# Experts' weights split two slots later, masks placed during the output projection, the identity's arrival on its own semaphore

## The edit

The identity's DMA signals ident_in instead of first_in; ScalarE and TensorE start on 16 of first_in (the first weights), TensorE waits for the identity ahead of the first transposes, VectorE ahead of its fp16 copy. ScalarE's high part of the experts' and the router's weights goes from between slots 1 and 2 to the end of slot 2, ahead of the SiLUs' place; VectorE's low part from the same place to slot 3, behind normalise. The six mask copies, three inside the maxima loop of slot 1 and three in that of slot 2, go behind normalise: two in slot 0 (q_rows and half of k_block), two in slot 1 (the other half and k_rows), two in slot 2 (q_block).

```diff
--- before.py
+++ after.py
@@ -243,6 +243,7 @@
         loaded, pool_const = sem("weights_loaded"), sem("pool_const")
         first_in, wo_in, experts_in = sem("first_in"), sem("wo_in"), sem("experts_in")
         zeroed, cleared, masked = {"A": sem("zeroedA")}, sem("cleared"), sem("masked")
+        ident_in = sem("ident_in")
         warm_written, ident_ready = sem("warm_written"), sem("ident_ready")
         w_hi_ready, w_split = sem("w_hi_ready"), sem("w_split")
         bias_scaled, v_bias_projected, out_bias_ready = (sem("bias_scaled"), sem("v_bias_projected"),
@@ -408,7 +409,7 @@
 
             load_input("A", 0)
             sp.dma_start(raw_b[:, 0:W_QB], weights[:, 0:W_QB]).then_inc(first_in, 16)
-            sp.dma_start(ident[:], c_ident).then_inc(first_in, 16)
+            sp.dma_start(ident[:], c_ident).then_inc(ident_in, 16)
             sp.dma_start(masks[:], c_masks).then_inc(loaded, 16)
             sp.dma_start(raw_b[:, W_QB:W_1], weights[:, W_QB:W_1]).then_inc(loaded, 16)
             sp.dma_start(bias[:], biases).then_inc(loaded, 16)
@@ -605,6 +606,8 @@
 
             def turn(a, n):
 
+                if (a, n) == ("A", 0):
+                    pe.wait_ge(ident_in, 16)
                 pe.wait_ge(normed[a], n + 1)
                 to = claim(side_bank, xt_ready[a], n + 1)
                 source = res["A"] if a == "A" else x2[:, n % 2]
@@ -830,7 +833,7 @@
                 experts(s, 3)
                 experts(s, 4)
 
-            pe.wait_ge(first_in, 32)
+            pe.wait_ge(first_in, 16)
             pe.wait_ge(w_split, 1)
             slot(-2)
             slot(-1)
@@ -996,6 +999,9 @@
                         silu(first, 2)
                     if piece == 3 or (piece == 4 and second is not None):
                         silu(first, 3)
+
+            def weight_hi(raw, first, last):
+                act.activation(w16[:, 0, first:last, :], raw, ACT.Copy, scale=W_SCALE).then_inc(w_hi_ready, 1)
 
             def slot(s):
                 u, v, w, after = unit(s), unit(s + 1), unit(s + 2), unit(s + 3)
@@ -1030,6 +1036,11 @@
                     maxima(*v)
                 if v in MAXIMA_BY_SCALAR:
                     send_maxima(*v)
+                if s == 2:
+                    act.wait_ge(experts_in, 48)
+                    act.activation(rw16[:, 0, :], rw[:], ACT.Copy, scale=W_SCALE).then_inc(w_hi_ready, 1)
+                if s == 2:
+                    weight_hi(raw_1, W_1, NW16)
                 silus(s, 0)
                 for i in (s + 1, s + 2):
                     if values_at(i) == s:
@@ -1041,10 +1052,7 @@
                 if any_experts and (unit(s + 1) or (u and u[0] == "B")):
                     load_table(ACT.Exp, 1)
 
-            def weight_hi(raw, first, last):
-                act.activation(w16[:, 0, first:last, :], raw, ACT.Copy, scale=W_SCALE).then_inc(w_hi_ready, 1)
-
-            act.wait_ge(first_in, 32)
+            act.wait_ge(first_in, 16)
             weight_hi(raw_b[:, W_QA:W_QB], W_QA, W_QB)
             input_hi("A", 0)
             slot(-2)
@@ -1052,11 +1060,7 @@
             weight_hi(raw_b[:, W_QB:W_1], W_QB, W_1)
             slot(-1)
             slot(0)
-            slot(1)
-            act.wait_ge(experts_in, 48)
-            weight_hi(raw_1, W_1, NW16)
-            act.activation(rw16[:, 0, :], rw[:], ACT.Copy, scale=W_SCALE).then_inc(w_hi_ready, 1)
-            for s in range(2, LAST_SLOT + 1):
+            for s in range(1, LAST_SLOT + 1):
                 slot(s)
 
 
@@ -1257,17 +1261,24 @@
                    .then_inc(masked, 1)
 
 
-            def masks_in(s, part):
+
+            def masks_in(s):
+                if s == 0:
+                    dve.wait_ge(scores_written["A"], 16)
+                    place_masks(q_rows["B"][0:S].rearrange("p c (b s) -> p (c b) s", s=S), 0)
+                if s in (0, 1):
+                    place_masks(k_block["B"][0:S, s].rearrange("p x (b s) -> p (x b) s", s=S), 1)
                 if s == 1:
-                    dve.wait_ge(scores_written["A"], 16)
-                    rows, blocks, kind = q_rows["B"], k_block["B"], 1
-                else:
                     dve.wait_ge(t_written["A"], 16)
-                    rows, blocks, kind = k_rows["B"], q_block["B"], 2
-                if part == 0:
-                    place_masks(rows[0:S].rearrange("p c (b s) -> p (c b) s", s=S), 0)
-                else:
-                    place_masks(blocks[0:S, part - 1].rearrange("p x (b s) -> p (x b) s", s=S), kind)
+                    place_masks(k_rows["B"][0:S].rearrange("p c (b s) -> p (c b) s", s=S), 0)
+                if s == 2:
+                    for x in range(2):
+                        place_masks(q_block["B"][0:S, x].rearrange("p x (b s) -> p (x b) s", s=S), 2)
+
+            def weight_lo(raw, first, last):
+                dve.scalar_tensor_tensor(out=w16[:, 1, first:last, :], in0=raw, scalar=W_SCALE,
+                                         in1=w16[:, 0, first:last, :], op0=ALU.mult, op1=ALU.subtract)\
+                   .then_inc(w_split, 1)
 
             def slot(s):
                 u, v, w = unit(s), unit(s + 1), unit(s + 2)
@@ -1286,8 +1297,6 @@
                         turned_lo(*before)
                     if t == 2 and w and w[0] == "B":
                         low_part(w, 1)
-                    if s in (1, 2) and t < 3:
-                        masks_in(s, t)
                     if t == 1 and finished is not None:
                         dve.wait_ge(expert_added, (E + 1) * finished + E + 1)
                         statistics(finished, "C", moe[:, finished % 2])
@@ -1297,6 +1306,12 @@
                     router_gates(before[1])
                 if u:
                     normalise(*u)
+                masks_in(s)
+                if s == 3:
+                    dve.wait_ge(w_hi_ready, 4)
+                    weight_lo(raw_1, W_1, NW16)
+                    dve.scalar_tensor_tensor(out=rw16[:, 1, :], in0=rw[:], scalar=W_SCALE, in1=rw16[:, 0, :],
+                                             op0=ALU.mult, op1=ALU.subtract).then_inc(w_split, 1)
                 add_experts(s, 1)
                 add_experts(s, 2)
                 if u:
@@ -1306,11 +1321,6 @@
                 add_experts(s, 3)
                 add_experts(s, 4)
 
-            def weight_lo(raw, first, last):
-                dve.scalar_tensor_tensor(out=w16[:, 1, first:last, :], in0=raw, scalar=W_SCALE,
-                                         in1=w16[:, 0, first:last, :], op0=ALU.mult, op1=ALU.subtract)\
-                   .then_inc(w_split, 1)
-
             def sum_out_bias():
                 dve.wait_ge(v_bias_projected, 1)
                 dve.tensor_tensor(out_bias[:, 0, :], place["out_bias"][:, 0:D], rows3[:, 0, :], ALU.add)\
@@ -1323,7 +1333,7 @@
             dve.wait_ge(in_hi["A"], 1)
             dve.tensor_tensor(xt16[:, 1, :], xt[:], xt16[:, 0, :], ALU.subtract).then_inc(in_split["A"], 1)
             slot(-2)
-            dve.wait_ge(first_in, 32)
+            dve.wait_ge(ident_in, 16)
             dve.tensor_copy(ident16[:], ident[:]).then_inc(ident_ready, 1)
             dve.wait_ge(loaded, 16 * 7)
             dve.tensor_scalar(bias_s[:], bias[:], W_SCALE, None, ALU.mult).then_inc(bias_scaled, 1)
@@ -1333,12 +1343,7 @@
             weight_lo(raw_b[:, W_QB:W_1], W_QB, W_1)
             dve.wait_ge(bias_scaled, 1)
             slot(0)
-            slot(1)
-            dve.wait_ge(w_hi_ready, 4)
-            weight_lo(raw_1, W_1, NW16)
-            dve.scalar_tensor_tensor(out=rw16[:, 1, :], in0=rw[:], scalar=W_SCALE, in1=rw16[:, 0, :],
-                                     op0=ALU.mult, op1=ALU.subtract).then_inc(w_split, 1)
-            for s in range(2, LAST_SLOT + 1):
+            for s in range(1, LAST_SLOT + 1):
                 slot(s)
 
 
```

## The program it belongs to

```python
x = _layernorm(x + attn(x, w_qkv, w_out))                   # A: 16 heads of 8, softmax over 64 keys
x = _layernorm(x + xattn(x, ctx, ctx, q_w, q_b, ..., o_b))  # B: rope on q and k, query i sees keys <= i
...
probs = softmax(xf @ router_w); topw, topi = top_k(probs, 2)
h  = silu(einsum('nd,edf->nef', xf, w1))
ye = einsum('nef,efd->ned', h, w2)
routed = einsum('ne,ned->nd', combine, ye)
shared = sigmoid(xf @ shared_gate_w) * ((silu(gate) * up) @ shared_down)
x = _layernorm(x + routed + shared)
```

## Baseline

| | before |
|---|---|
| time, median of 3 runs | 436.03 us (435.68 to 437.44) |
| profiled execution: its own time, its span | 434.46 us, 432.4 us |
| TensorE matmul busy | 374.7 us (87%) |
| VectorE busy | 329.9 us (76%) |
| ScalarE busy | 222.6 us (51%) |
| GpSimd busy | 177.6 us (41%) |
| the chain that ended last | PE 52%, DVE 33%, issue 6%, POOL 3%, ACT 3%, DMA 2% |
| mean granted TensorE clock | 0.975 |

### One profiled run, no edit

One profiled execution on the slowest core, in us unless ns is written; L12 is line 12 of the kernel. 1 busy time (PEld: TensorE's weight loads), 2 busy tenths in 40 slices (PEclk: granted clock), 3 DMA queues, 4 the chain that ended last, 5 costly groups with the idle time before them and its releaser, 6 DMA issues.

```text
span 432.4 us, 15862 instructions
## 1 busy us (share of the span) xinstructions
PE 374.7 (87%) x6628; PEld 278.8 (64%) x6628; DVE 329.9 (76%) x940; ACT 222.6 (51%) x400; POOL 177.6 (41%) x167
## 2 busy tenths in 40 slices
PE   3477796777879999999999999999989999898892
PEld 1136564555567677867776777777667788575672
DVE  5566665976549769886988698878897698397975
ACT  3224336434444757555755676564535575624430
POOL 8944467426312714181427234544535150221221
PEclk9999879999889999999999999999999999999997
DMA  6677636733853277427741673348231804000001
GB/s 197 221 213 233 210 129 137 208 102 111 132 180 99 81 141 202 125 67 139 193 126 62 150 147 97 118 117 131 93 85 50 174 14 92 4 2 0 26 1 49
DMA packets 26583, 50.34 MB, mean 116 GB/s; under 512 B 3984, under 2 KB 17296, under 8 KB 24976
## 3 DMA queue, kind: packets, MB, share of 16 engines
q1 hardware_dynamic: 26304, 48.90, 43.3%
q10 hardware_dynamic: 208, 0.43, 0.4%
HBM read 34.37 MB, written 14.68 MB: 113 GB/s over the span
## 4 chain that ended last, share of the span: by engine, by line
PE 52%; DVE 33%; issue 6%; POOL 3%; ACT 3%; DMA 2%; SPq 1%; POOLq 0%; DVEq 0%; ACTq 0%
PE bank L622 10%; PE bank L739 9%; DVE moe L1224 7%; PE bank L676 7%; PE bank L686 6%; PE bank L707 5%; PE bank L557 4%; DVE inv_den L1109 3%; PE bank L559 3%; PE bank L558 3%; DVE neg_maxB L1102 3%; DVE stats L1133 2%; PE bank L612 2%; DVE roped L1082 2%; DVE neg_maxA L1102 1%
## 5 line engine op out<-in xcount | busy, mean ns | idle before, releaser
L939 ACT ACTIVATE probs<-bank 128x512 f32<-128x512 f32 x128 | 69.6, 597 | 59.5 <-PE bank L622 58.3
L1224 DVE SCALAR_TENSOR_TENSOR moe<-bank,gate,moe 128x128 f32<-128x128 f32 x256 | 71.8, 343 | 12.8 <-PE bank L739 11.8
L739 PEld LDWEIGHTS bank<-w,act_h 128*128 128x128 f32 x576 | 72.1, 191 | 12.2 <-ACT act_h L959 5.6
L959 ACT ACTIVATE act_h<-bank 128x512 f32<-128x512 f32 x72 | 41.9, 593 | 72.6 <-PE bank L559 72.1
L739 PE MATMUL bank<-w,act_h 128*128 128x128 f32 x576 | 75.5, 279 | 3.5 <-ACT act_h L959 3.3
L1102 DVE TENSOR_REDUCE neg_maxA<-bank 128x8 f16<-128x512 f32 x64 | 40.4, 684 | 16.8 <-PE bank L622 16.8
L1102 DVE TENSOR_REDUCE neg_maxB<-bank 128x8 f16<-128x512 f32 x64 | 40.4, 688 | 2.1 <-PE bank L622 2.1
L686 PE MATMUL bank<-probs,den_ones 128*32 128x128 f32 x1024 | 41.2, 280 | 0.0
L707 PE MATMUL bank<-wo,ctx_s 128*64 128x128 f32 x512 | 33.2, 285 | 1.9 <-DVE ctx_s L1118 1.9
L557 PE MATMUL bank<-x2t,w 128*128 128x512 f16 x84 | 33.0, 392 | 2.1 <-ACT v_blockA L882 1.4
L452 POOL TENSOR_TENSOR veps<-mean_varB,eps 128x4 f32<-128x4 f32 x8 | 1.6, 201 | 77.1 <-DVE mean_varB L1136 77.1
(11 more groups left out here) (172 smaller groups left out, 800.0 us busy)
## 6 DMA issues: line engine op xcount, KB each, us to landing
k_blockB<-scratch_kB SPq DMA_DIRECT2D x16, 192.0 KB
q_rowsB<-scratch_qB SPq DMA_DIRECT2D x8, 384.0 KB
q_blockB<-scratch_qB SPq DMA_DIRECT2D x16, 192.0 KB
k_rowsB<-scratch_kB SPq DMA_DIRECT2D x8, 384.0 KB
q_rowsA<-scratch_qA SPq DMA_DIRECT2D x7, 384.0 KB
k_blockA<-scratch_kA SPq DMA_DIRECT2D x28, 96.0 KB
k_rowsA<-scratch_kA SPq DMA_DIRECT2D x7, 384.0 KB
q_blockA<-scratch_qA SPq DMA_DIRECT2D x24, 96.0 KB
```

The lines of the kernel that those rows point to most:

```text
L739: mm = pe.matmul(to[:, t * P:(t + 1) * P], source[:, t * P:(t + 1) * P], w2[:, e, :], start=True, stop=True)
L939: act.activation(probs[:, (TILES * s + t) % RING, half * 512:half * 512 + 512], place["t", a, n, t, half][:, :], ACT.Exp, scale=SCALE)\
L959: act.activation(act_h[:, index % 4, :], place["h", n, e][:, :], ACT.Silu, scale=1 / W_SCALE).then_inc(silu_ready, 1)
L1224: ins = dve.scalar_tensor_tensor(out=moe[:, n % 2, t, :], in0=place["expert", n, e][:, t * P:(t + 1) * P], scalar=gate[:, n % 2, t, column ...
```

## On the chip

The kernel now needs 1.4% less time.

| | before | after |
|---|---|---|
| time, median of 6 runs | 435.86 us (432.05 to 437.44) | 429.06 us (426.03 to 433.81) |
| ratio | | 0.9864, 95% interval 0.9819 to 0.9909 |
| profiled execution: its own time, its span | 434.46 us, 432.4 us | 426.03 us, 424.0 us |
| TensorE, VectorE busy | 374.7 us, 329.9 us | 369.7 us, 329.1 us |
| GpSimd busy | 177.6 us | 172.5 us |

By the ratio the change is worth 5.9 us (4.0 to 7.9). Beside the kernel before on another chip, over more runs, the same changed kernel had a ratio of 0.9897 (0.9863 to 0.9931), 4.5 us. The profiled execution of after is the fastest of its six, so the two traces, 8.4 us of span apart, show more than the change: part of that is where TensorE's clock was low. In this case the granted clock falls in a few stretches of each execution, and these lie elsewhere from one execution to the next.

What follows compares the result with a forecast made beforehand. Where the change acts, VectorE's chain of waits bounds the kernel slot by slot, with TensorE's own work bounding slot 2 afterwards. Terms 3.4 + 1.2 + 0.3 - 0.4 gave 4.5 us less: 431.5 us, range 428.5 to 434.6.

Steps and rivals of the forecast that it cites:

- TensorE takes over in slot 2: Slot 2: some 6.5 us of VectorE work leaves, TensorE's own work then bounds it, so only about 3.4 us return.
- slot 1: Slot 1: GpSimd's norm-ending step, which transposes wait for, and rope_sum ran longer beside copies; 1.2 us gained.
- what the moved work costs: Moved copies fall into VectorE's output-projection waits, the late weight split into a slot 3 wait; cost 0.4 us.
- slot 2's residual: End of slot 2: two copies overrun VectorE's wait by some 0.35 us; only this residual is on the chain, cost 0.4.
- Slot 0: End of slot 0: two copies, 2.4 us, fit into VectorE's 3.41 us wait for the output projection; no cost counted.
- the 0.35 expected: End of slot 1: two copies, 2.4 us, overrun VectorE's 2.07 us wait by some 0.35, off the chain.
- The late half of the split: Slot 3: VectorE's late weight split fits into a 3.1 us wait; no cost counted.
- the identity: Kernel start: ScalarE waited for the identity until 4.39 us; weights were issued 0.46 us ahead of it, worth 0.3.
- The way to the other side: GpSimd's 3.51 us clear, starting earlier, delays inv_hi and mask copies on the chain; with lower TensorE clock 438 us; slower 0.05.

## Looking back

### Why the prediction was right, and which terms were off

The prediction was 431.5 us, 4.5 us less; measured were 429.06 us (ratio 0.9864) and, against the kernel before on another chip, 431.26 us (ratio 0.9897), 5.9 and 4.5 us less by the ratios.

A slot is one attention unit's softmax, context and output projection. inv_den is the reciprocal of the softmax sums near its end, inv_hi the fp16 high part of that, ctx_s the scaled context that goes into the output projection, and resA the residual added behind it.

**The main cause.** In slots 1 and 2 the chain of waits ran through work in VectorE's queue that could be done elsewhere: the experts' weight split and 4.0 us of mask copies in slot 2, a mask copy ahead of inv_den in slot 1, and beside another copy there a GpSimd step that took 2.12 us instead of 1.04. Moved alone, the weight split gave a ratio of 0.9945, 2.4 us (433.73 against 435.49 us), and the six copies alone 0.9931, 3.0 us (431.61 us). In slot 2, from TensorE's first matmul to inv_den at a granted clock of 1.00, before took 14.25 us (14.26 in a second trace), either the split or the last three copies taken away 12.44, and both 11.51. The two overlap: 1.8 and 1.8 make 2.7. The 11.51 is from one trace; the changed kernel without the identity's part took 12.55, in a trace where TensorE stood 1.60 us with nothing in the profile that released it.

**Right: TensorE takes over in slot 2.** The prediction said that of 6.5 us removed only about 3.4 would come back, as TensorE's own work bounds the slot. Its work stayed at 11.0 us, VectorE's fell from 13.6 of 15 us to 9.8 of 13, and VectorE now waits 2.07 us for scores where it had waited for none. The term was 2.7 us, not 3.4.

**Mis-sized: slot 1.** It was put at 1.2 us, the GpSimd step that a copy held up and the transposes wait for. That mechanism is there: the step that ends the norm took 2.11 or 2.12 us in the four traces with the copy beside it and 1.04 in each of the six without, and from resA to the transposes that gave 1.05 us (6.78 with the weight split alone moved, 5.73 in after). But the slot gained 2.3 us at equal clock. From resA to inv_den it took 15.49 us with the copies in the loop and 13.81 without (1.68). The 0.63 us beyond the GpSimd step are the third copy: it stood in VectorE's queue between the last rotary step and the last score maxima, 1.12 us of the chain in before and 1.48 with the weight split alone moved, and with it gone inv_den waits 0.81 us for TensorE instead. The prediction took that copy only for what it did to GpSimd's rope_sum. And inv_hi fell from 1.06 us to 0.39 (0.67), because it now begins 0.85 us into the GpSimd operation beside it, and not 0.17, so that this one has nearly ended. The prediction had seen inv_hi only as a danger. The Trainium skill, page "SBUF — State Buffer", section "Who interferes with whom", says that VectorE's copies and casts in a two-port mode and GpSimd share a pair of ports as an exclusive lock, and that whichever issues later waits for the other's end. The traces agree: each of the two engines waited in turn, GpSimd at 62.25 in before, where rope_sum took 2.18 us and ended 1.1 us after the copy of 62.09, and VectorE at 62.44 in after, whose copy of 1.20 us ended 1.1 us after the clear it had met. At the norm's step of 51.19 the copy is recorded 0.01 us later, so that this row does not show who came first.

**Too high: what the moved work costs.** 0.4 us were put for slot 2's residual behind two copies; resA started 2.88 us after ctx_s instead of 2.76, 0.12 us later, as the copies took 2.34 us together. Slot 0 was put at nothing, from a wait of 3.41 us; but TensorE's clock was at 0.78 to 0.80 there, and at 1.00 the wait is 2.07 in two traces, so that two copies cost the same 0.12 us there. In slot 1 resA came 1.8 us late and not the 0.35 expected, since GpSimd's clear held one copy for 2.90 us; the chain does not go through that resA. The late half of the split cost nothing: 1.48 and 0.16 us in slot 3, with 0.59 us of VectorE's wait left over in the four traces with the clock at 0.99 or 1.00 there, and 1.86 in after, where it was low.

**Without effect: the identity.** Put at 0.3 us. The first weight split starts 0.42 us earlier (3.97 for 4.39); it started at 3.92 to 4.02 us in three traces with the identity's own semaphore and at 4.27 to 4.75 in the seven others. With this part alone the kernel took 436.26 us against 435.49 (ratio 1.0017, interval 0.9978 to 1.0055); the whole change without it was no slower than with it (430.37 and 431.26 us). Whether its 0.4 us reach the end can't be told within that interval.

**The way to the other side.** It was that GpSimd's 3.51 us clear catches inv_hi. The change brought it nearer: inv_hi begins 0.42 us ahead of the clear now, 1.09 us before. It happened in the profiled execution of the masks alone (2.83 us) and of the change without the identity's part (2.25 us), both times after TensorE had stood 0.80 or 1.40 us ahead of inv_den, and cost about 2 us against 0.39. These two executions took 434.02 and 432.92 us, 2.4 and 2.6 us more than the medians of their kernels, with TensorE's stand included. So the danger was real, but in these two it cost less than half of the 6.5 us between the forecast of 431.5 and the 438 put for this case. Both kernels were still faster in the median. How often it happens in the unprofiled runs is open.

**The sum, mended.** 2.3 for slot 1 and 2.7 for slot 2, less about 0.25 for the copies in slots 0 and 2, make 4.8 us, within both measured intervals. That the predicted sum of 4.5 lies so near is in part luck: slot 1 was 1.1 us too low, slot 2 was 0.7 and the identity 0.3 too high, and these nearly cancel. The two profiled executions differ by 8.4 us since before's ran at half clock in slot 1 (0.56 and 0.59 from 52 to 60 us), which cost it 2.35 us: 17.84 us from resA to inv_den for 15.49 in two traces of the same slot at full clock. Another 1.3 us went in slot 0's output projection, 4.10 us from ctx_s to resA at 0.78 to 0.80 for 2.76 in two traces at 1.00.

### What to carry to other kernels

Work that an engine can do at any time belongs into its own long waits, not between the steps that others wait for; what it gives back is bounded by the next engine, so take the busy time of both in that stage before adding up what leaves. When moving VectorE copies, look at what GpSimd runs beside both the old and the new place: here about a third of the gain (1.05 and 0.67 of 4.8 us) was GpSimd's and the cast's time, in rows that the edit does not touch. Compare stages at equal granted clock before reading a cause from two traces.

### What the runs showed of the hardware

- A 64x4096 f16 copy of 1.20 us on VectorE made GpSimd's 1.04 us operation take 2.12, and took 2.90 us itself when GpSimd's clear had started first. In both cases the one that waited ended about 1 us after the other.
- A slot of the same work took 17.84 us with a granted clock of 0.56 to 0.59 over 8 us of it and 15.49 at 1.00. The low stretches lay at 12 to 34 us in some executions and at 40 to 60 in others of nearly the same program, and the changed kernel had the first in one trace and a clock of 1.00 over all of 12 to 60 us in another. Single runs of one kernel spread over 6 us (432.91 to 439.34).
- TensorE stood 0.80, 1.08, 1.40 and 1.60 us ("issue") inside a row of matmuls, in three of ten traces and in slots 1 and 2, with no releaser in the profile. What it waited for was not tried. Where VectorE's queue was behind at that time, the stand of 1.08 us reached it as 0.16 us only.
